# A fused attention and mixture layer: order of the prologue on GpSimd, ScalarE and TensorE

## The edit

GpSimd waits for a new semaphore, which VectorE raises after its norm of pair 1's first two tiles, before it rotates the second sequence of pair 0. The shift of pair 1 is made in two steps over four columns in place of four steps over one. ScalarE makes pair 1's rounded rows before the two value copies of pair 0 and not between them. TensorE does six products whose results are not read, at four places of its prologue: three at its start, one each behind the folded q and k weights, the angles and the folded product of Wv.

```diff
@@ GpSimd
             norm_rows(1)
+            pool.wait_ge(xn1_dve, 1)
             rope(0, 1)
@@ ScalarE
             qk_first(1)
-            act.wait_ge(shift1, 1)
+            act.wait_ge(shift1, 2)
             normalise(1)
...
                 if a == 0:
+                    rows_up(1)
                     v_first(0)
-                    rows_up(1)
                     v_first(1)
@@ VectorE
             dve.wait_ge(pool1, 1)
-            for t in range(PT):
-                last = dve.tensor_scalar(nm1[:, 1, t:t + 1], mean1[:, 1, t:t + 1], rs1[:, 1, t:t + 1], 1.0, ALU.mult, ALU.add)
-            last.then_inc(shift1, 1)
+            dve.tensor_tensor(nm1[:, 1, :], mean1[:, 1, :], rs1[:, 1, :], ALU.mult).then_inc(shift1, 1)
             dve.wait_ge(shift1, 1)
+            dve.tensor_scalar(nm1[:, 1, :], nm1[:, 1, :], 1.0, None, ALU.add).then_inc(shift1, 1)
+            dve.wait_ge(shift1, 2)
             for t in (0, 1):
-                dve.tensor_scalar(xn[:, t, :], x_all[:, rows(1, t)], rs1[:, 1, t:t + 1], nm1[:, 1, t:t + 1],
-                                  ALU.mult, ALU.add).then_inc(xn_ready, 1)
+                last = dve.tensor_scalar(xn[:, t, :], x_all[:, rows(1, t)], rs1[:, 1, t:t + 1], nm1[:, 1, t:t + 1],
+                                         ALU.mult, ALU.add)
+            last.then_inc(xn1_dve, 1)
@@ TensorE
             def turn_x(n):
-                pe.wait_ge(xn_ready, 4 * n)
+                pe.wait_ge(xn_ready, 4 * n - 2)
+                if n == 1:
+                    pe.wait_ge(xn1_dve, 1)
...
+            def stay_warm(times):
+                for _ in range(times):
+                    pe.matmul(ps_s1[:, 0:P], ident[:, :], ident[:, :], start=True, stop=True)
+
+            pe.wait_ge(pool_consts, 2)
+            stay_warm(3)
             pe.wait_ge(dve_consts, 2)
...
             pe.matmul(ps_a[:, 0:2 * E], centre[:, :], w_raw[:, 0:2 * E], start=False, stop=True).then_inc(fold_qk, 1)
+            stay_warm(1)
             pe.wait_ge(diag_ready, 1)
...
             last.then_inc(angle_mm, 1)
+            stay_warm(1)
             first_turn(0)
             pe.wait_ge(wvo_loaded, 16)
             pe.matmul(ps_z0[:, 0:P], w_raw[:, 2 * E:3 * E], centre[:, :], start=True, stop=True).then_inc(fold_turn, 1)
+            stay_warm(1)
             first_qk(0)
```

More of the change, by code:

```diff
@@ L165, in layer @@
         link1, var1, pool1, rstd1 = sem("link1"), sem("var1"), sem("pool1"), sem("rstd1")
-        xn_ready, xt_done, xt_out, xt_low = sem("xn_ready"), sem("xt_done"), sem("xt_out"), sem("xt_low")
+        xn1_dve, xn_ready, xt_done, xt_out, xt_low = sem("xn1_dve"), sem("xn_ready"), sem("xt_done"), sem("xt_out"), sem("xt_low")
         qkv_done, qk_out, v_out = sem("qkv_done"), sem("qk_out"), sem("v_out")
```

## What the kernel has to compute

```python
def layernorm(x): return (x - mean(x)) / sqrt(var(x) + 1e-5)

def attn(x):                      # x: [16, 256, 128]
    q, k, v = x @ Wq + bq, x @ Wk + bk, x @ Wv + bv      # two heads of 64
    q[..., 32:], k[..., 32:] = rotate(q[..., 32:]), rotate(k[..., 32:])
    return softmax(q @ k.T / 8) @ v @ Wo + bo

def ffn(x):
    weights = softmax(l2norm(x @ Wp.T + bp) @ l2norm(sim) * exp(min(temp, CLAMP)))
    e = argmax(weights)
    return x @ W.T + weights[e] * ((x @ Wd[e].T) @ Wu[e].T)

x = x + layernorm(attn(layernorm(x)))
x = x + layernorm(ffn(layernorm(x)))
```

## Where the time went without the edit

| what | value |
|---|---|
| median of 3 runs | 147.53 us |
| the profiled execution: its own time | 147.57 us |
| its span | 145.8 us |
| TensorE busy | 132.0 us (91%) |
| VectorE busy | 126.7 us (87%) |
| ScalarE busy | 111.3 us (76%) |
| GpSimd busy | 90.4 us (62%) |
| chain that ended last, by engine | PE 70%, DVE 16%, ACT 4%, issue 3%, POOL 2%, DMA 2% |

### Profiler output for the unedited kernel

The page is one execution under the profiler, slowest core; times in us unless marked ns, Lnnn a source line. Parts: engine busy times, 40 slices in busy tenths (PEclk is TensorE's granted clock), DMA queues, the critical chain, the costliest instruction groups (busy, mean ns, idle before and its releaser), DMA issues.

```text
span 145.8 us, 3179 instructions
## 1 busy us (share of the span) xinstructions
PE 132.0 (91%) x903; PEld 110.4 (76%) x903; DVE 126.7 (87%) x591; ACT 111.3 (76%) x376; POOL 90.4 (62%) x160
## 2 busy tenths in 40 slices
PE   0989689999999989999999999999999999997850
PEld 0567467888798869887988898889878986986730
DVE  7878869999796999899989998899889789899953
ACT  3657486796998799979988997899799948845360
POOL 6320935750949897849775976697656774347652
PEclk9999999999999999999999999999999999999998
DMA  3632330000000000200020002000200020000024
GB/s 88 186 127 82 84 132 0 9 0 0 0 7 0 0 0 4 72 0 0 4 73 4 0 0 73 3 0 0 74 0 4 2 72 0 4 0 2 0 72 144
DMA packets 5266, 4.83 MB, mean 33 GB/s; under 512 B 594, under 2 KB 5250, under 8 KB 5250
## 3 DMA queue, kind: packets, MB, share of 16 engines
q1 hardware_dynamic: 5104, 4.51, 9.9%
q10 hardware_dynamic: 146, 0.13, 0.3%
HBM read 2.54 MB, written 2.10 MB: 32 GB/s over the span
## 4 chain that ended last, share of the span: by engine, by line
PE 70%; DVE 16%; ACT 4%; issue 3%; POOL 2%; DMA 2%; POOLq 1%; DVEq 0%; ACTq 0%
PE ps_a L1371 9%; PE ps_s L1351 9%; PE ps_z L1394 5%; PE ps_b L1371 5%; PE ps_c L1371 4%; PE ps_a L1361 4%; PE ps_b L1361 3%; PE ps_c L1361 3%; PE ps_s L1340 2%; PE ps_s L1382 2%; PE ps_d L1330 2%; PE ps_d L1328 2%; PE ps_d L1329 2%; PE ps_b L1321 2%; PE ps_c L1340 2%
## 5 line engine op out<-in xcount | busy, mean ns | idle before, releaser
L449 ACT ACTIVATE probs<-ps_s,neg_max 128x256 f32<-128x256 f32 x60 | 25.2, 489 | 8.6 <-DVE neg_max L693 8.6
L693 DVE TENSOR_REDUCE neg_max<-ps_s 128x2 f32<-128x512 f32 x30 | 19.7, 679 | 0.6 <-PE ps_s L1351 0.5
L1351 PE MATMUL ps_s<-qk_t 64*128 64x256 f32 x120 | 17.2, 405 | 0.0
L1371 PE MATMUL ps_a<-v_all,probs_t 128*128 128x129 f32 x120 | 16.5, 280 | 0.0
L1371 PEld LDWEIGHTS ps_a<-v_all,probs_t 128*128 128x128 f32 x120 | 14.6, 192 | 2.0 <-issue 2.0
L1351 PEld LDWEIGHTS ps_s<-qk_t 64*128 64x128 f32 x120 | 10.5, 190 | 4.9 <-issue 4.3
L713 DVE SCALAR_TENSOR_TENSOR x_all<-y_all,rsy,x_all 128x128 f32<-128x128 f32 x32 | 12.5, 403 | 1.6 <-POOL rsy L297 0.7
L282 POOL TENSOR_TENSOR turn<-qk,sin_x 128x256 f32<-128x256 f32 x15 | 11.2, 748 | 2.4 <-ACT qk L435 2.3
L285 POOL TENSOR_TENSOR qk<-qk,cos_x 128x256 f32<-128x256 f32 x15 | 12.0, 798 | 1.2
L293 POOL TENSOR_TENSOR inv_norm<-norm,power 128x4 f32<-128x4 f32 x7 | 7.2, 1028 | 8.2 <-DVE norm L762 8.1
L297 POOL TENSOR_TENSOR rsy<-var_y,power 128x4 f32<-128x4 f32 x6 | 6.1, 1024 | 9.0 <-ACT sq_y L460 9.0
(11 more groups left out here) (355 smaller groups left out, 448.8 us busy)
## 6 DMA issues: line engine op xcount, KB each, us to landing
x_all<-x SPq DMA_DIRECT2D x7, 256.0 KB, 2.7
out<-x_all SPq DMA_DIRECT2D x7, 256.0 KB, 2.1
x_all<-x SPq DMA_DIRECT2D x2, 128.0 KB, 2.7
out<-x_all SPq DMA_DIRECT2D x2, 128.0 KB, 1.7
w_raw<-w_attn ACTq DMA_DIRECT2D x1, 128.0 KB, 2.7
w_raw<-w_attn SPq DMA_DIRECT2D x1, 128.0 KB, 2.9
bo_bp<-vectors SPq DMA_DIRECT2D x1, 80.0 KB, 3.4
ffn_raw<-w_ffn SPq DMA_DIRECT2D x1, 71.5 KB
```

What stands on the lines that cost most here:

```text
L449: last = act.activation(probs[:, u, j, :], scores_of(n, u)[:, j * T:(j + 1) * T], ACT.Exp, bias=neg_max[:, u, j:j + 1])
L693: dve.tensor_reduce(neg_max[:, u, :], scores_of(n, u)[:, :].rearrange("p (j k) -> p j k", j=TILES), AX.X, ALU.max, negate=True).then_inc(m ...
L1351: last = pe.matmul(scores_of(n, 2 * b + h)[:, j * T:(j + 1) * T], qk_t[r, b, 0, j * P:(j + 1) * P], qk_t[r, b, 1, :], start=True, stop=True)
L1371: last = pe.matmul(unit_of(n, u)[:, j * VW:(j + 1) * VW], probs_t[:, u, i, j * P:(j + 1) * P], v_all[:, at:at + VW], start=(i == 0), stop= ...
```

## Measured

Faster: a run takes 0.57% less time than it did.

The changed kernel takes 146.73 us (median of 6 runs, 146.56 to 146.92) against 147.57 us (median of 6 runs of the kernel before, 147.44 to 147.76). The ratio is 0.9943, 95% interval 0.9933 to 0.9953: faster by 0.84 us. The forecast was 146.2 us, in a range of 145.4 to 147.1.

The account below looks back on a forecast made before the run. The second pair's norm was taken to limit the start and TensorE the passes behind it. A start 1.4 us sooner, with 0.1 us charged for dead products, gave 147.5 - 1.3 = 146.2 us, 8 times in 10 between 145.4 and 147.1.

Parts of the forecast that it names:

- The norm beside the rotation costs 1.07 us on the path: Pair 1's two VectorE norm steps take 1.67 us beside GpSimd's rotation, 0.60 us with GpSimd idle; 1.07 us leaves the path.
- Two linked steps in place of four save 0.2 us of the shift: Pair 1's shift on VectorE: four steps (0.58 us) become two of about 0.18 us each, saving about 0.2 us.
- The rounded rows ahead of the value copies bring them 0.37 us more: ScalarE's rounded rows of pair 1 began 0.37 us after the exponentials ended; moving the value copy behind them gains about that.
- The rotation becomes the new wait, and the projection begins 1.4 us sooner: Rotation ends near 19.2 us instead of 18.0 and holds TensorE's turn; pair 1's projection starts near 20.0 us, 1.4 sooner.
- The dead products cost 0.1 us in all: TensorE's prologue: two unread products ahead of the first turn may delay it by up to 0.5 us; 0.1 us was charged.
- The three at the start are free: Three unread TensorE products run before any input has come, so they were claimed to cost nothing.
- hoped-for return by the clock: Closed gaps on TensorE may bring the 2.4 GHz level earlier; VectorE's own sequence limits this to some 0.3 us.
- The start's gain reaches the end: Behind the prologue TensorE bounds the passes (70% of the chain), so the start's gain carries through: 147.5 - 1.3 us.

## Review

### Why the prediction was right, and which of its terms were mis-sized

The main cause of the measured gain is that VectorE's norm of pair 1 no longer runs beside GpSimd's rotation. With the wait for the norm as the only change the kernel took 146.26 us against 147.24 us, and with only that wait taken out of the change it took 148.02 us instead of 146.73.

The traces give each part of the start its size: the time from the first q and k products to the end of VectorE's norm, and from there to pair 1's first projection, in us.

| kernel | to the norm's end | from there to the projection |
|---|---|---|
| before | 9.54 | 3.33 |
| with the dead products alone | 9.55 | 3.32 |
| with GpSimd's wait alone | 8.48 | 3.32 |
| the change without dead products, copies in their old order | 8.26 | 3.32 |
| the change without dead products | 8.27 | 2.97 |
| the change | 8.26 | 2.98 |
| the change without GpSimd's wait | 9.54 | 2.98 |

The wait is worth 1.06 us, the shorter shift 0.22 us with the wait and nothing without it, and the order of the copies 0.35 us, in the pair that differs by it alone and in every other. Together they are the 1.63 us by which the projection begins sooner once the dead products are left out (21.42 and 19.79 us).

- **The norm beside the rotation costs 1.07 us on the path: right.** Before, each of the two norm steps took 0.87 us while GpSimd ran its three rotation steps; in the changed kernel each took 0.34 us, both together 0.60 us instead of 1.67. The two steps before ended at 18.09 us, 0.08 us after the last rotation step (18.01 us). In the kernel without the wait the norm likewise ended 0.08 us behind the rotation, at 19.04 and 18.96 us. The rotation's steps in the prologue took 0.72 to 0.75 us with and without the norm beside them: only VectorE paid. The Trainium skill ("SBUF — State Buffer", section "Who interferes with whom") says that VectorE and GpSimd share one pair of ports as an exclusive lock, held for a whole instruction, and that the one that comes second is blocked; the norm that ends just behind the rotation agrees with a lock. Which came second these records do not show: VectorE's first norm step begins at 16.42 us, 0.06 us ahead of the GpSimd step (16.48 to 17.21 us) that it outlasts.
- **Two linked steps in place of four save 0.2 us of the shift: right, but only with the wait.** From the shift's first step to the norm's first step it was 0.61 us before and 0.40 us after (16.73 to 17.13 us). With the wait taken out of the change the norm ended 9.54 us behind the first q and k products, as before the change.
- **The rounded rows ahead of the value copies bring them 0.37 us more: right, and more of it reached the projection than forecast.** The forecast let TensorE's turn of the rotated rows take most of it, with the projection near 20.0 us. The projection gained 0.35 us by the order. The times do not show it by themselves: without the dead products the old order took 145.88 us and the new one 145.96, as a VectorE step in the third pass took 0.21 us in the profiled execution of the one and 0.77 us in that of the other.
- **The rotation becomes the new wait, and the projection begins 1.4 us sooner: right in kind, 0.2 us too little, and spoilt by the dead products.** With these left out the rotation ended at 19.25 us (forecast 19.2), the low part was ready at 19.50 us (forecast 19.5) and the projection began at 19.79 us, right behind TensorE's turn of the rotated rows (from 19.41 us) and 1.63 us sooner than before. In the changed kernel as it is, the projection began 0.71 us sooner.
- **The dead products cost 0.1 us in all: mis-sized.** They cost 0.77 us (146.73 us with them, 145.96 without), and 0.62 us when added alone to the kernel before (148.20 against 147.58). The three at the start are free, as forecast: with these alone kept the kernel took 145.93 us. The two ahead of the first turn moved it by 0.97 us (6.93 to 7.90 us), of which 0.2 us is a later first input in that execution, and by 0.75 us (to 7.68 us) when added to the kernel before; the forecast allowed for at most 0.5 us and set a hoped-for return by the clock against it. No return is to be seen: the eight score products that lie at the step to the shorter pitch took 1.32 us before and 1.60 us after, and 1.59 us with the dead products left out of the change. With the dead products added to the kernel before, the eight took 1.13 us, and the projection began 0.69 us later all the same (22.11 against 21.42 us).
- **The start's gain reaches the end: right.** The lead was 0.71 us at pair 1's projection, 0.72 us at 115.8 us, and 0.8 us in the span.

The sum was a start 1.4 us sooner and 0.1 us for the dead products, which gave 146.2 us. The start gained 1.63 us and the dead products cost 0.77, and the kernel took 146.73 us. That a gain taken 0.2 us too small made up for part of a cost taken 0.7 us too small is luck.

### What to carry to other kernels

Where a VectorE step takes two or three times its usual length, look at what GpSimd runs in the same stretch, and move the work that the path does not wait for behind the work that it does: one wait gave some 1.0 us here. Filling work for TensorE was free here only where the engine stood still for longer than the filling took; in a short wait of a chain it became the chain. And two times that agree do not show that a part is worth nothing: the order of the copies gained 0.35 us at the projection, and one step that fell the other way in a later pass hid it. Compare the traces stage by stage before dropping a part.

### What the runs showed of the hardware that was not expected

- **The moment at which TensorE's products get their shorter pitch did not follow the dead products.** The granted clock reads 1.00 in all these stretches of the profiles, but the 256-column products of the prologue come every 0.21 us before the scores, as at the 1.2 GHz level, and every 0.12 us behind them, as at 2.4 GHz. The eight score products, in which or just ahead of which the step falls, took 1.32 us in the kernel before, 1.13 us with the dead products alone, 1.60 us in the changed kernel, 1.59 us without its dead products and 1.81 us with only the three at the start. So the six dead products went with a shorter group once (1.13 against 1.32 us) and with no shorter one once (1.60 against 1.59 us), and with the same TensorE program and only GpSimd's wait taken out the group took 1.35 us and not 1.60. The Trainium skill ("TensorE: Matmul & The Clock Gate", section "What's actually happening") says that the monitor behind the clock runs freely and does not start with the kernel, so that the point of the step varies; these lengths agree with that.
- **A tiny VectorE step loses nearly as much as a large one.** The 128x4 product of the shift took 0.62 us beside the rotation and 0.16 us without it, a 128x128 step of the norm 0.87 and 0.34 us.
- **A meeting of VectorE and GpSimd in a later pass can fall either way, and moves the run by some 0.5 us.** With only the three dead products at the start kept, one run took 145.29 us and three took 145.91 to 145.98. The timeline of the one at 145.29 us, VectorE and GpSimd in the third pass:

```profile
50.85 0.84 POOL L282 TENSOR_TENSOR turn<-qk,sin_x 128x256 f32<-128x256 f32 x1 [0.17 <-ACT qk L436]
50.89 0.22 DVE L808 TENSOR_TENSOR gated<-gate,gated 128x60 f32<-128x60 f32 x1
51.02 0.82 DVE L714 SCALAR_TENSOR_TENSOR x_all<-y_all,rsy,x_all 128x128 f32<-128x128 f32 x1
```

The timeline of the kernel without any dead product (145.91 us in its profiled execution), the same three instructions:

```profile
50.95 0.73 POOL L282 TENSOR_TENSOR turn<-qk,sin_x 128x256 f32<-128x256 f32 x1 [0.17 <-ACT qk L436]
50.99 0.77 DVE L808 TENSOR_TENSOR gated<-gate,gated 128x60 f32<-128x60 f32 x1
51.68 0.34 DVE L714 SCALAR_TENSOR_TENSOR x_all<-y_all,rsy,x_all 128x128 f32<-128x128 f32 x1
```

  Both records of VectorE's step begin 0.04 us behind GpSimd's. In the first VectorE's step takes 0.22 us and GpSimd's is the longer one; in the second VectorE's takes 0.77 us. TensorE waits for that step (`gated` is what it turns next), and the following `ps_z` group begins at 57.13 us in the first and at 57.74 us in the second, though the two were only 0.08 us apart at 42.7 us: 0.53 us more. Of the eight kernels' profiled executions, two have the short step, this one and that of the change without dead products and with the copies in their old order; in the other six it took 0.76 or 0.77 us. Times of two kernels are comparable to a few tenths of a microsecond only where it fell the same way. What tips it was not tried, and runs without a trace do not show which way they went.
